# Two transformers: output product, norm and feed-forward on pairs of tiles, with 256 columns

### What does this kernel compute?

```python
h = shift_token(x)                       # second half of the features one row down
q, k, v = split(h @ wqkv)                # heads of 64
q, k = l2norm(q) * qs, l2norm(k) * ks    # then rotary_xpos(q, k)
o = local_attention(q, k, v)             # softmax over the own and the previous window
x = x + o @ wo
h = shift_token(x)
h = (h - mu) / sqrt(var + 1e-05) * lg + lb
a, g = split(h @ w1 + b1)                # 341 + 341
x = x + (a * gelu(g)) @ w2 + b2
```

### Which lines change?

`tail`, `ffn` and `last` now take a pair of tiles `u`, in three successive slots of every 2 x NG. Output product, the two residual sums, gate, up and down products run with 256 columns; statistics and transposes run twice, the power of the norm once on two columns. Gate and up need 3 chunks of 256 columns each, which no longer fit one bank: the products are issued as gate 0 and 1, up 0 and 1, and gate 2 with up 2 (`both2`). The query transpose stands between the two weighings in every slot. The core of the diff:

```diff
-        part = lambda s, k: (s - k) // NG - 1 if (s - k) % NG == 0 and 0 <= (s - k) // NG - 1 < NT else None
+        part = lambda s, k: (s - k) // (2 * NG) - 1 if (s - k) % (2 * NG) == 0 and 0 <= (s - k) // (2 * NG) - 1 < NU else None
...
-        yT, sh2, lnP, fT = (misc[:, i * P:(i + 1) * P] for i in range(4))
+        yT = lnP = misc[:, 0:W]
+        sh2 = fT = misc[:, W:2 * W]
...
+                def mix_heads(u):
+                    l = layer_of(2 * u)
+                    pe.wait_ge(T_in.sem, T_in.at(copied["o", 2 * u * NG + 2 * NG - 1]))
+
+                    if u:
+                        pe.wait_ge(tile_done.sem, tile_done.at(u - 1, 2))
                     for c in range(4 * NG):
-                        m = pe.matmul(yT, w_o[:, l % 2, c, :], oT[:, c // 4, c % 4, :], start=(c == 0), stop=(c == 4 * NG - 1))
+                        m = pe.matmul(yT, w_o[:, l % 2, c, :], oT[:, c // 4, c % 4, :, :].rearrange("p i k -> p (i k)"), start=(c == 0), stop=(c == 4 * NG - 1))
                     m.then_inc(y_up.sem, 1)
...
+                def gate_up(u):
+                    l = layer_of(2 * u)
+                    pe.wait_ge(lnT_in.sem, lnT_in.at(u, 1))
+                    for kind, parts in (("gate01", ((1, 0), (1, 1))), ("up01", ((0, 0), (0, 1))), ("both2", ((1, 2), (0, 2)))):
+                        bank = turn_bank(kind, u)
+                        for i, (half, c) in enumerate(parts):
+                            at, size = HC[c]
                             lo = half * hid + at
-                            m = pe.matmul(bank[0:size, c * P:(c + 1) * P], w_1[:, l % 2, lo:lo + size], lnT[:, :], start=True, stop=True)
+                            m = pe.matmul(bank[0:size, i * W:(i + 1) * W], w_1[:, l % 2, lo:lo + size], lnT[:, :], start=True, stop=True)
                         m.then_inc(T_up.sem, 1)
...
-                    if turn is not None and ffn is None:
+                    if now is not None:
+                        weigh(now, 0)
+                    if turn is not None:
                         turn_qk("q", turn)
                     if now is not None:
-                        weigh(now, 0)
                         weigh(now, 1)
-                    if turn is not None and ffn is not None:
-                        turn_qk("q", turn)
                     if tail is not None:
-                        b, lo = columns(tail)
-                        pe.wait_ge(x1_in.sem, x1_in.at(tail, 2))
-                        pe.transpose(sh2, resid1[:, b, lo:lo + P], ident[:, :]).then_inc(sh2_up.sem, 1)
+                        turn_residual(tail)
...
                     if ffn is not None:
 
                         act.activation(spare[:, 0:1], g["half"][0:1, 0:1], ACT.Gelu)
-                        l = layer_of(ffn)
-                        bank = turned("gate", ffn)
+                        l = layer_of(2 * ffn)
                         for c, (at, size) in enumerate(HC):
-                            act.activation(gg[0:size, c, :], bank[0:size, c * P:(c + 1) * P], ACT.Gelu,
+                            if c != 1:
+                                bank = turned("gate01" if c == 0 else "both2", ffn)
+                            act.activation(gg[0:size, c, :], bank[0:size, (c % 2) * W:(c % 2 + 1) * W], ACT.Gelu,
                                            bias=b_1[0:size, l % 2, 1, c:c + 1]).then_inc(gelu_in.sem, 1)
...
                     if tail is not None:
                         v.wait_ge(sh2_up.sem, sh2_up.at(tail))
-                        v.bn_stats(stats[:, :], sh2).then_inc(lnd.sem, 1)
-                        v.wait_ge(lnd.sem, lnd.at(tail, 1))
-                        v.bn_aggr(mv[:, :], stats[:, :]).then_inc(lnd.sem, 1)
-                        v.wait_ge(lnd.sem, lnd.at(tail, 2))
-                        v.tensor_scalar(vare[:, :], mv[:, 1:2], LN_EPS, None, ALU.add).then_inc(lnd.sem, 1)
+                        for i in range(2):
+                            v.bn_stats(stats[:, i, :], sh2[:, i * P:(i + 1) * P]).then_inc(lnd.sem, 1)
+                        for i in range(2):
+                            v.wait_ge(lnd.sem, lnd.at(tail, i + 1))
+                            v.bn_aggr(mv[:, i, :], stats[:, i, :]).then_inc(lnd.sem, 1)
+                        v.wait_ge(lnd.sem, lnd.at(tail, 4))
+                        v.tensor_scalar(vare[:, :], mv[:, :, 1], LN_EPS, None, ALU.add).then_inc(lnd.sem, 1)
```

More of the change, by code:

```diff
@@ L214, in transformer @@
     NT = depth * TILES
+    NU = NT // 2
+    W = 2 * P
     ND = 3 if window < HD else 2
@@ L234, in transformer @@
                 wa_job[kind, n] = len(wa_job)
-        for kind, n in (("p0", now), ("p1", now), ("gate", ffn), ("up", ffn), ("q", turn), ("k", turn), ("o", now)):
+        for kind, n in (("p0", now), ("p1", now), ("gate01", ffn), ("up01", ffn), ("both2", ffn), ("q", turn), ("k", turn), ("o", now)):
             if n is not None:
@@ L238, in transformer @@
                 T_list.append((kind, n))
-    copied = {job: k for k, job in enumerate(job for job in T_list if job[0] not in ("gate", "up"))}
+    copied = {job: k for k, job in enumerate(job for job in T_list if job[0] not in ("gate01", "up01", "both2"))}
     with Stage(nc, name) as st:
@@ L275, in transformer @@
         o = st.sb("o", [P, 4, 2, HD])
[L276 to L280, removed]
+        oT = st.sb("oT", [P, NG, 4, 2, P])
+        stats = st.sb("stats", [P, 2, 6])
+        mv = st.sb("mv", [P, 2, 2])
+        vare = st.sb("vare", [P, 2])
+        rstd = st.sb("rstd", [P, 2])
         ln = st.sb("ln", [P, 2, DIM])
-        lnT = st.sb("lnT", [P, P])
+        lnT = st.sb("lnT", [P, W])
         spare = st.sb("spare", [1, 2])
-        gg = st.sb("gg", [P, NH, P])
-        hT = st.sb("hT", [P, NH, P])
+        gg = st.sb("gg", [P, NH, W])
+        hT = st.sb("hT", [P, NH, W])
         wa = st.bank("wa", [P, 3, 512])
@@ L320, in transformer @@
         sh2_up = st.event("sh2_up")
-        lnd = st.event("lnd", 4)
+        lnd = st.event("lnd", 7)
         rooted = st.event("rooted")
@@ L371, in _ @@
                         if layer_of(t):
-                            sp.wait_ge(tile_done.sem, tile_done.at(layer_of(t) * TILES - 1, 2))
+                            sp.wait_ge(tile_done.sem, tile_done.at(layer_of(t) * TILES // 2 - 1, 2))
                         load(layer_of(t) + 1)
@@ L399, in _ @@
                     if tail is not None:
-                        pool.wait_ge(lnd.sem, lnd.at(tail, 3))
-                        pool.tensor_tensor(rstd[:, :], vare[:, :], g["half"][:, 0:1], ALU.pow).then_inc(rooted.sem, 1)
+                        pool.wait_ge(lnd.sem, lnd.at(tail, 5))
+                        pool.tensor_tensor(rstd[:, :], vare[:, :], g["half"][:, 0:2], ALU.pow).then_inc(rooted.sem, 1)
                     if ahead is not None:
@@ L428, in turn_bank @@
                         was, m = T_list[j - 2]
[L429 to L432, removed]
+                        if was == "gate01":
+                            pe.wait_ge(gelu_in.sem, gelu_in.at(m, 2))
+                        elif was in ("up01", "both2"):
+                            pe.wait_ge(h_in.sem, h_in.at(m, 2 if was == "up01" else NH))
                         else:
@@ L445, in project @@
                         if l and gi == 0:
-                            pe.wait_ge(tile_done.sem, tile_done.at(t - TILES, 2))
+                            pe.wait_ge(tile_done.sem, tile_done.at((t - TILES) // 2, 2))
                     at = {"q": 0, "k": 1, "v": 2}[kind] * INNER + gi * 512
@@ L515, in mix_heads, with turn_residual @@
                     for c in range(4 * NG):
-                        m = pe.matmul(yT, w_o[:, l % 2, c, :], oT[:, c // 4, c % 4, :], start=(c == 0), stop=(c == 4 * NG - 1))
+                        m = pe.matmul(yT, w_o[:, l % 2, c, :], oT[:, c // 4, c % 4, :, :].rearrange("p i k -> p (i k)"), start=(c == 0), stop=(c == 4 * NG - 1))
                     m.then_inc(y_up.sem, 1)
[L519 to L524, removed]
+                def turn_residual(u):
+                    b, lo = columns(2 * u)
+                    pe.wait_ge(x1_in.sem, x1_in.at(u, 2))
+                    for i in range(2):
+                        m = pe.transpose(sh2[:, i * P:(i + 1) * P], resid1[:, b, lo + i * P:lo + (i + 1) * P], ident[:, :])
+                    m.then_inc(sh2_up.sem, 1)
@@ new lines, in turn_norm @@
+                def turn_norm(u):
+                    pe.wait_ge(lnd.sem, lnd.at(u, 7))
+                    for i in range(2):
+                        m = pe.transpose(lnP[:, i * P:(i + 1) * P], ln[:, i, :], ident[:, :])
+                    m.then_inc(lnT_up.sem, 1)
+                def gate_up(u):
[5 more added lines that the diff above has]
+                            at, size = HC[c]
@@ L525, in gate_up, with down @@
                             lo = half * hid + at
-                            m = pe.matmul(bank[0:size, c * P:(c + 1) * P], w_1[:, l % 2, lo:lo + size], lnT[:, :], start=True, stop=True)
```

(34 more changed lines are left out.)

### What does the profiler show before the change?

One profiled execution on the slowest core, in us unless ns is written; L12 is line 12 of the kernel. 1 busy time (PEld: TensorE's weight loads), 2 busy tenths in 40 slices (PEclk: granted clock), 3 DMA queues, 4 the chain that ended last, 5 costly groups with the idle time before them and its releaser, 6 DMA issues. The chain is left out here.

```text
span 4175.8 us, 100713 instructions
## 1 busy us (share of the span) xinstructions
PE 3727.0 (89%) x40109; PEld 2537.5 (61%) x40109; DVE 2876.0 (69%) x6495; ACT 2445.6 (59%) x5007; POOL 2305.8 (55%) x2225
## 2 busy tenths in 40 slices
PE   7975999997999979999999999999999998758886
PEld 4653555543665646666666666666666666646665
DVE  3346445411665648888888888888888887548885
ACT  2222555523454547777777777777777776437775
POOL 1004000001121248888888888888888886247773
PEclk9996999998999989999999999999999999879998
DMA  0000000000000012112112112112111111120010
GB/s 20 2 8 22 1 1 1 2 27 7 2 2 2 2 56 58 41 41 67 41 41 67 41 42 66 43 41 67 41 41 41 41 41 29 33 68 22 22 24 20
DMA packets 103246, 128.49 MB, mean 31 GB/s; under 512 B 38232, under 2 KB 55680, under 8 KB 101888
## 3 DMA queue, kind: packets, MB, share of 16 engines
q1 hardware_dynamic: 102784, 122.05, 10.9%
HBM read 31.95 MB, written 3.54 MB: 8 GB/s over the span
## 5 line engine op out<-in xcount | busy, mean ns | idle before, releaser
L398 POOL TENSOR_TENSOR t_inv<-t_ssq,half 128x8 f32<-128x8 f32 x448 | 779.6, 1743 | 89.9 <-DVE t_ssq L674 69.7
L449 PE MATMUL t_wa<-t_w_qkv,t_resid 128*128 128x512 f32 x1344 | 695.0, 617 | 57.4 <-DMA t_b<-in_L_ffn_b 54.6
L409 POOL TENSOR_TENSOR t_ra<-t_qn,t_rot 128x512 f32<-128x512 f32 x448 | 569.7, 1272 | 84.6 <-DVE t_qn L681 76.1
L598 ACT ACTIVATE t_p<-t_p 128x384 f32<-128x384 f32 (+1 forms) x448 | 241.0, 538 | 331.4 <-DVE t_p L698 322.4
L707 DVE TENSOR_TENSOR t_ra<-t_ra,t_rb 128x512 f32<-128x512 f32 x448 | 309.5, 713 | 123.6 <-POOL t_rb L411 123.6
L478 PEld LDWEIGHTS t_T<-ident,t_p 128*96 128x96 f32 (+1 forms) x1792 | 191.7, 128 | 312.2 <-ACT t_p L598 280.2
L410 POOL TENSOR_TENSOR t_rb<-t_qn,t_rot 128x256 f32<-128x256 f32 x448 | 367.6, 821 | 0.0
L411 POOL TENSOR_TENSOR t_rb<-t_qn,t_rot 128x256 f32<-128x256 f32 x448 | 333.1, 744 | 0.0
L449 PEld LDWEIGHTS t_wa<-t_w_qkv,t_resid 128*128 128x128 f32 x1344 | 212.5, 192 | 176.5 <-issue 146.8
L672 DVE TENSOR_REDUCE t_ssq<-t_sq 128x8 f32<-128x512 f32 x448 | 304.7, 680 | 13.9 <-ACT t_sq L590 10.4
L486 PE MATMUL t_T<-ident,t_ra 128*128 128x128 f32 x1792 | 269.1, 277 | 42.5 <-ACT t_gg L637 31.9
(11 more groups left out here) (400 smaller groups left out, 8410.1 us busy)
## 6 DMA issues: line engine op xcount, KB each, us to landing
t_v<-t_vn SPq DMA_DIRECT2D x192, 198.0 KB, 2.6
t_v<-t_vn SPq DMA_DIRECT2D x248, 132.0 KB, 2.4
t_v<-t_vn SPq DMA_DIRECT2D x144, 66.0 KB, 1.9
t_w_qkv<-in_L_ffn_Wqkv SPq DMA_DIRECT2D x6, 1536.0 KB
t_v<-t_nothing SPq DMA_DIRECT2D x48, 66.0 KB, 1.9
t_w_o<-in_L_ffn_Wo SPq DMA_DIRECT2D x6, 512.0 KB
f_h<-t_L_ffn_h_w SPq DMA_DIRECT2D x2, 1024.0 KB, 8.0
t_w<-in_L_ffn_W SPq DMA_DIRECT2D x6, 341.0 KB
```

Source lines behind the costliest of these rows:

```text
L398: pool.tensor_tensor(inv[:, n % 2, r, :], ssq[:, n % 2, r, :], g["half"][:, 0:8], ALU.pow).then_inc(inved.sem, 1)
L409: pool.tensor_tensor(ra[:, n % 2, r], qn[:, r], spread(cos, 1, 8), ALU.mult).then_inc(cosd.sem, 1)
L449: pe.matmul(bank, resid[:, b, lo:lo + P], w_qkv[:, l % 2, at:at + 512], start=True, stop=True).then_inc(wa_up.sem, 1)
```

### How long did it take before?

| what | us |
|---|---|
| median of the timed runs | 4184.54 |
| the profiled execution, its own time | 4177.53 |
| its span in the trace | 4175.8 |
| busy PE / VectorE / ScalarE / GpSimd | 3727.0 / 2876.0 / 2445.6 / 2305.8 |
| 16-head transformer, first to last power of GpSimd | 1531.1 to 3509.7 |
| 8-head transformer, the same | 3719.9 to 4102.4 |
| two rotations in a row in the 8-head transformer start at | 3979.46 and 3992.17 |

### Did it help?

New time over old: 1.0172, so slower.

The changed kernel takes 4255.05 us, the median of 4 runs (4249.29 to 4261.93), beside 4183.3 us for the kernel before on the same chip: ratio 1.0172, 95% interval 1.0154 to 1.0189. It is 72 us slower. The profiled execution has a span of 4260.2 us, with PE busy for 3751.3, VectorE 2894.8, ScalarE 2234.7 and GpSimd 2272.5 us.

What follows compares the result with a forecast made beforehand. GpSimd was to hold slots at about 9.05 us while gathered work lengthened two of four: 42.65 against 41.34 us, 62 us lost over 48 quadruples, 10 us back in the eight-head transformer; predicted 4,235 us, range 4,150 to 4,305.

Steps and rivals of the forecast that it cites:

- The change takes little from TensorE: Matrix passes: time goes by columns, so 256 columns take about 0.25 us and a pair costs what two tiles cost.
- A slot cannot go under about 9.05 us, whatever TensorE does: 16-head transformer: GpSimd works almost without a gap, its rotations starting 9.04 us apart in slots without feed-forward work.
- The feed-forward slot: 16-head transformer: third product pair waits for table and two gelus, a second normalisation precedes the maxima; 9.89 becomes 12.2 us.
- The norm slot: 16-head transformer, output product and norm: 1.9 us more product, 0.5 us more statistics, less 1.5 us lead; 10.78 becomes 11.6.
- the lead: Norm slot: 1.5 us gained in the empty slot before it was to be taken off the added work.
- The slot after the feed-forward: 16-head transformer: this slot waits for the down product and was put at 9.75 us.
- the sum, 42.65 us for four slots: 16-head transformer: the four slots together, against 41.34 us before, 1.3 us more in each quadruple.
- the 62 us forecast for the 16-head transformer: Loss in the 16-head transformer: 1.3 us more in each of 48 quadruples, 62 us.
- The 10 us expected back in the eight-head transformer: Eight-head transformer: slots of 12.71 us become 12.6 and 12.2 in turn, 10 us back over 32 slots.
- The strongest way to the other side: Lead from short slots covers long ones; TensorE's own work, about 39.5 us in four slots, sets pace: about 4,090 us; faster 0.20.
- VectorE was to save about 1.2 us in four slots: VectorE saves about 1.2 us in four slots, but this ends no tile.
- ScalarE's saved table load: ScalarE saves one of two rounds of table loads of 1.28 us, but this ends no tile.

### Why the direction and the sum were right, and where the terms were not

One turn of the loop is a slot; it issues the work of one group, 8 heads of a tile. In the 16-head transformer a pair of tiles now takes four slots, 48 times over: one with output product and norm statistics, one with the feed-forward, one with the last residual, and an empty one, to which none of this work falls.

The main cause of the slowdown is a wait that the pairing brought. With 256 columns, six gate and up products no longer fit two PSUM banks; the third pair waits until the gelu table is loaded and two gelus have emptied the first bank, 1.09 us of an idle TensorE in each feed-forward slot. With the third pair in a bank that is free at that time, and nothing else changed, the kernel took 4176.39 us instead of 4255.05, 0.24% faster than before the change. The second cause is the gathering: the norm slot is full of TensorE work (12.00 of 12.26 us), while the slot emptied for it cannot go under GpSimd's 9.0 us. With half of the output product issued in the empty slot the kernel took 4215.59 us, and with both edits 4137.2 us, 1.1% faster than before.

The two together are worth 118 us, more than the loss of 72 us, for the kernel before had waits of its own: its TensorE was idle for 2.00 us in four slots, and with both edits it is idle for 1.21 us. Of the 2.00 us, 1.74 us lay in the feed-forward slots of the two tiles, in each 0.34 us for a gelu and 0.38 us for the weighed values; the one feed-forward slot of the changed kernel has 1.60 us. So beside the kernel before, nearly all of the idle time that was added (2.00 to 3.11 us) lies in the emptied slot, 1.09 us, and the wait for the gelus is what ate the gain of pairing in the feed-forward slot: without it 0.51 us of idle time is left there. In the 16-head transformer, which lost 71.6 us, taking the wait away gave 59.8 us back; in the eight-head one, which had lost nothing, it gave 19.4 us.

Point by point:

- "The change takes little from TensorE", as passes go by columns, was right: 39.32 us of work in four slots before, 39.64 us after; a pass of 256 columns took 0.226 us, twice that of 128 columns less 0.02 us.
- "A slot cannot go under about 9.05 us, whatever TensorE does" was right: the empty slot took 8.98 us with GpSimd busy for 8.93, and with seven eighths of one of the rotation's two sine products left out, which took 0.97 us off GpSimd's work there, it took 8.01 us while the long slots kept their 12.2 us.
- The feed-forward slot was put at 12.2 us and took 12.22, and its wait was named. Its share was not: the forecast told the loss as work gathered into two of four slots, with this wait one of two things in one slot. Removing it took 1.32 us off the slot and 79 us off the kernel, more than the whole loss and twice what spreading the output product gave.
- The norm slot was put at 11.6 us and took 12.26. The term that failed is the lead, the time by which TensorE runs ahead of GpSimd, of 1.5 us from the empty slot. In the kernel before, scoring starts 0.64 us after the rotation in that slot (2599.74 against 2599.10), after the change 0.03 us ahead of it (2579.26 against 2579.29): a lead of 0.67 us, since the empty slot itself waits 0.41 us for the rotated queries and 0.64 us for the weighed values. The product added 1.67 us (3.62 against 1.95), not 1.9. The forecast's own terms add up to 11.68, not 11.6; with the two measured ones in their place they give 12.28 us.
- The slot after the feed-forward was put at 9.75 us and took 9.29; this miss of 0.46 us covered most of the one before. So it is in part luck that the sum, 42.65 us for four slots, came out at 42.75; the 62 us forecast for the 16-head transformer were 71.6.
- The 10 us expected back in the eight-head transformer did not come: 386.0 us before and 385.2 us after. Its two slots took 12.50 and 12.85 us, 25.35 us where 24.8 had been put, and the same wait of 1.09 us stands in the longer one. Without the wait it took 365.8 us, so a gain was there and the wait took it.
- "The strongest way to the other side", lead from the short slots covering the long ones, did not happen: TensorE gathers little lead, since it waits in the empty slot itself, and in the long slots GpSimd has caught up with it and waits (2.50 and 3.31 us) for statistics and normed queries that come behind TensorE's work.
- VectorE was to save about 1.2 us in four slots. It did not: it was busy for 36.27 us after against 2 x 17.80 = 35.60 us before. Its add behind the rotation took 0.89 us in the mean where it had taken 0.71; why was not tested.
- Of ScalarE's saved table load it was said that it ends no tile; that missed what the remaining one does. The load took 1.28 us and the first gelu began 1.40 us after the load did (2597.23 to 2598.63), right in front of the bank that TensorE needs.

The Trainium skill, "ScalarE: Activation LUTs", section "What ACT_TABLE_LOAD costs", gives about 1283 ns for the load, which this trace shows as 1.28 us, and with a drain 2.66 us for every switch. Here the gelu started 1.42 us after the preceding copy had ended (2596.62 + 0.59 to 2598.63), so the measured 1.42 us decides.

The place of the query transpose between the two weighings, left out of the forecast, cost 22 us: with the transposes where they had stood the changed kernel took 4232.98 us.

### What carries over to other kernels?

Before pairing tiles to widen a matrix pass, see whether the pass time goes by columns; if it does, as here, the pairing saves TensorE little but waits, and a new wait can eat all of that. Widening doubles the PSUM footprint too: look for the product that now waits for a bank, and for a bank that lies idle just then. Work gathered into fewer slots leaves slots that another engine may hold at its own length, so spread it: moving half of the output product into the emptied slot gave 39.5 us here.

### What did the runs show of the hardware that had not been expected?

The two mends added up (39.5 and 78.7 us apart, 117.9 us together). Agreement to 0.3 us is closer than the runs of one kernel, which lie some 4 to 13 us apart, but the traces show it as well: the median round of four slots fell by 0.81, by 1.31 and with both by 2.12 us. And the wait of 1.09 us was worth 1.32 us a slot (12.22 to 10.90 us). The row of the eight products ahead of it lasts 2.01 us in both kernels, but without the wait the third pair starts 1.85 us after them (2609.23 to 2611.08): products in a row overlap in the timeline, and a wait between them costs that overlap too. TensorE's busy time in that slot fell from 10.62 to 10.39 us.
